# A macaron block on eight cores: new homes for attention buffers, the last rotation on GpSimd, spare matmuls between two stages

**Profiler page.** The page is one execution under the profiler, slowest core; times in us unless marked ns, Lnnn a source line. Parts: engine busy times, 40 slices in busy tenths (PEclk is TensorE's granted clock), DMA queues, the critical chain, the costliest instruction groups (busy, mean ns, idle before and its releaser), DMA issues.

```text
span 557.4 us, 8570 instructions; the slowest of 8 cores (551.8 to 557.4 us)
## 1 busy us (share of the span) xinstructions
PE 514.9 (92%) x2874; PEld 338.9 (61%) x2874; DVE 441.8 (79%) x1262; ACT 257.0 (46%) x593; POOL 190.3 (34%) x244
## 2 busy tenths in 40 slices
PE   2889999999967899999999999999999799999997
PEld 1568888888845454444444444444344678788885
DVE  5597998887867978899999988898413789787865
ACT  4430352422324147687878786878556331213000
POOL 7111445181786435242424313131105031302111
PEclk9998999999968569899999999999969999999999
DMA  7710206058665657071916161014200220201010
GB/s 201 204 39 1 76 20 208 1 148 158 204 172 94 195 90 116 18 119 22 192 27 111 32 106 22 2 23 102 67 11 1 62 78 1 76 1 38 2 47 29
DMA packets 28844, 43.41 MB, mean 78 GB/s; under 512 B 4280, under 2 KB 20512, under 8 KB 28032
## 3 DMA queue, kind: packets, MB, share of 16 engines
q1 hardware_dynamic: 28416, 42.76, 32.7%
q0 software_dynamic: 384, 0.10, 0.1%
HBM read 25.58 MB, written 16.91 MB: 76 GB/s over the span
## 4 chain that ended last, share of the span: by engine, by line
PE 66%; DVE 18%; POOL 4%; issue 3%; DMA 3%; ACT 2%; SPq 2%; POOLq 0%; DVEq 0%
PE ps_upper L497 20%; PE ps_lower L497 14%; PE ps_upper L1372 10%; DVE ps_lower L1233 9%; PE ps_upper L1356 9%; PE ps_lower L1342 7%; DMA rawE<-in_L_ffn_We_dram 2%; POOL Qop L1156 2%; ACT W L1297 1%; PE ps_lower L485 1%; PE ps_lower L1452 1%; PE ps_upper L485 1%; DVE mx L1233 1%; POOL V L1179 1%; DVE rot L906 1%
## 5 line engine op out<-in xcount | busy, mean ns | idle before, releaser
L1233 DVE CUSTOM_DVE_ANT_0 ps_lower<-ps_lower,mask 128x128 f32<-128x128 f32 (+7 forms) x256 | 187.0, 787 | 29.0 <-PE ps_lower L1342 27.7
L1297 ACT ACTIVATE W<-ps_upper 128x512 f32<-128x512 f32 (+3 forms) x384 | 160.5, 499 | 57.9 <-PE ps_upper L1356 57.1
L1342 PE MATMUL ps_lower<-Kop,Qop 64*128 64x512 f32 (+2 forms) x384 | 113.4, 412 | 12.6 <-DVE mx L1233 10.4
L1356 PE MATMUL ps_upper<-Qop,Kop 64*128 64x512 f32 (+2 forms) x384 | 116.4, 431 | 1.0 <-ACT W L1297 0.4
L1216 POOL TENSOR_SCALAR_AFFINE_SELECT W<-W 128x512 f32<-128x512 f32 x64 | 40.6, 635 | 166.7 <-ACT W L1297 166.7
L497 PE MATMUL ps_lower<-We,xTa 128*128 128x512 f32 x384 | 97.4, 410 | 0.0
L1356 PEld LDWEIGHTS ps_upper<-Qop,Kop 64*128 64x128 f32 x384 | 59.7, 192 | 56.9 <-ACT W L1297 44.9
L497 PE MATMUL ps_upper<-We,xTc 128*128 128x512 f32 x384 | 92.8, 398 | 0.0
L497 PEld LDWEIGHTS ps_lower<-We,xTa 128*128 128x128 f32 x384 | 74.1, 196 | 17.2
L1372 PE MATMUL ps_upper<-W,V 128*32 128x512 f32 (+3 forms) x768 | 82.9, 522 | 0.8
L1342 PEld LDWEIGHTS ps_lower<-Kop,Qop 64*128 64x128 f32 x384 | 62.1, 199 | 35.3 <-DVE mx L1233 28.3
(11 more groups left out here) (144 smaller groups left out, 569.6 us busy)
## 6 DMA issues: line engine op xcount, KB each, us to landing
q_split<-part SPq DMA_DIRECT2D x16, 256.0 KB, 3.1
k_split<-part SPq DMA_DIRECT2D x16, 256.0 KB, 3.2
Qop<-q_split SPq DMA_DIRECT2D x16, 256.0 KB, 5.7
Kop<-k_split SPq DMA_DIRECT2D x16, 256.0 KB, 7.3
rawE<-in_L_ffn_We_dram SPq DMA_DIRECT2D x8, 256.0 KB, 6.7
x<-acca SPq DMA_DIRECT2D x4, 512.0 KB, 3.0
v<-V SPq DMA_DIRECT2D x4, 512.0 KB, 4.1
Qop<-q_split SPq DMA_DIRECT2D x16, 128.0 KB, 6.2
```

The source lines that it names most:

```text
L1233: dve.tensor_tensor_reduce(tile, tile, m.mask[:, S - w:S], 1.0, LOWEST, ALU.add, ALU.max, m.mx[:, column:column + 1]).then_inc(s.maxed, 1)
L1297: act.activation(m.W[r % SLOTS][:, HEADS[h], c0:512], self.small_bank("score", row * HG + h)[:, c0:512], ACT.Exp, scale=float(DK) ** -0.5) ...
L1342: ins = pe.matmul(s.psM[:, to:to + cols], m.Q[n][half_of(h), item // HALF, h % PAIRS, qt % 4 * P:(qt % 4 + 1) * P], m.K[n][half_of(h), h % ...
L1356: pe.matmul(self.small_bank("score", row)[:, c:512], K[half_of(head), head % PAIRS, kt * P:(kt + 1) * P], Q[half_of(head), j, head % PAIRS ...
```

**Old kernel.**

| what | before |
|---|---|
| time, median of 3 runs | 559.33 us (558.78 to 560.37) |
| the profiled execution's own time | 559.09 us |
| its span, slowest core (core 2) | 557.4 us |
| spans of all cores | 551.8 to 557.4 us |
| PE busy | 514.9 us (92%) |
| DVE busy | 441.8 us (79%) |
| ACT busy | 257.0 us (46%) |
| POOL busy | 190.3 us (34%) |
| mean granted clock, core 2 | 0.951 |
| moved by DMA | 43.41 MB, mean 78 GB/s |

**Reference program.**

```python
x = x + 0.5 * ffn(layernorm(x), Wg, We, be)
x = x + attn(layernorm(x), Wq, bq, Wk, bk, Wv, bv, Wo, bo, positions)
x = x + 0.5 * ffn(layernorm(x), Wg, We, be)

def ffn(h):                                   # top 2 of 8 experts
    probs = softmax(h @ Wg)
    top_vals, top_idx = top_k(probs, 2)
    gates = top_vals / sum(top_vals)
    return sum(gates * (h @ We + be)[top_idx])

def attn(h):                                  # causal, with rotary positions
    Q, K, V = rope(h @ Wq.T + bq), rope(h @ Wk.T + bk), h @ Wv.T + bv
    scores = where(causal, Q @ K.T / sqrt(16), -1e9)
    return (softmax(scores) @ V) @ Wo.T + bo
```

**Modification.** Buffers of phase b get other homes: the exponentials W0 to W3 move to memory that is free earlier, the query and key operands of groups 3 and 4 to where raw, rotated and split values of phase a lie, and phase c's X, OT, attn and aT go there too. `fill` holds 26 maxima where it held 24, its tail stages stand at other places, projections are cut into halves, and 21 spare matmuls (`FILLERS`) stand at four places. The last unit's query rotation and query low part go from DVE to POOL; its key rotation is cut in two, and all splits of the last unit are set behind score rows of group 0. The last unit's stores come after group 2's loads, group 4's loads after group 2's first maxima, and the waits follow the new homes.

```diff
--- before.py
+++ after.py
@@ -103,7 +103,7 @@
 BANKS = 4
 HALF = MT // 2
 CARRY = 4
-FILL = [*range(HALF), "turn", *range(HALF, MT - 2 * CARRY)]
+FILL = [*range(HALF), "turn", *range(HALF, HALF + 10)]
 
 
 QUERY_TILES = (0, 3, 1, 2)
@@ -150,8 +150,8 @@
 
 
 
-FIRST = ("mssmssmmmmwsmsswsmsosswwtsmmmmsmsssmmmmwwmmsmsmsmm"
-         "ssmmsssmossswsmssmssssmmsstwwssmmsswwssmmswsmssmss")
+FIRST = ("wwmsmssssmmssmsosmwmmmtmmmsmmsssmmswmsmsmmmsssmwm"
+         "sswsssommssswssmmswtsssmssmswssmswmssswsmmsswssms")
 STEADY = ("mssmsssmsmswwtsmsmsmommmssmmswwsmssmmmmsssmwsmms"
           "wssomsmsswtssmmswssmssmsswssmsmswsssmwsssmmwsmss")
 LAST = ("sswsmswosmmsssmswssstwwsssssssssw"
@@ -174,10 +174,13 @@
 
 
 
-TAIL_AT = {"stats": 0, "norm": 3, "hi": 7, "out_q": 8, "out_k": 8, "lo": 8, "out_v": 9, "turn": 10, "rs": 10,
-           "project_q": 12, "group_1": 13, "rotate_q": 13, "project_k": 14, "rotate_k": 14, "hi_q": 15,
-           "project_v": 15, "lo_q": 17, "lo_k": 18, "hi_k": 21}
-
+TAIL_AT = {"stats": 0, "rs": 0, "group_1": 0, "norm": 3, "turn": 11, "hi": 11, "lo": 12, "project_q0": 16, "project_q1": 16,
+           "out_q": 16, "project_k0": 19, "rotate_q": 19, "out_k": 20, "project_k1": 21, "project_v0": 23, "project_v1": 25,
+           "out_v": 25, "spread_v": 25}
+
+
+FILLERS = {4: 9, 8: 7, 11: 3, 12: 2}
+SPARE = {21: 1, 22: 3, 24: 1, 26: 2, 27: 2, 28: 1, 62: 1, 64: 1, 66: 1}
 
 
 N_STAGES = {"attend0": 0, "turn0": 0, "turn1": 6, "turn2": 7, "turn3": 9, "attend1": 10, "attend2": 13,
@@ -186,9 +189,6 @@
 V_STAGES = {"turn": 7, "hi": 14, "lo": 15, "router": 16, "logits": 19, "gates": 28, "first0": 30, "top": 34,
             "logits_out": 41, "acc": 46, "gap": 48, "bias": 48, "gates_out": 50, "first1": 50}
 N_START, V_START = (23, 75), (83,)
-
-
-SPARE = {21: 1, 22: 3, 24: 1, 26: 2, 27: 2, 28: 1}
 
 
 class Kernel:
@@ -261,11 +261,15 @@
             m.K.append(arena.take(f"Kop{len(m.K)}", [P, PAIRS, S], FR))
 
 
+        weights = lambda arena, n: arena.take(f"W{n}", [P, HG, 512])
+        with_ones = lambda arena, n: arena.take(f"V1{n}", [P, KT, HG, 2 * DK])
+        sums = lambda arena, n: arena.take(f"O{n}", [P, S])
         at, b, c0 = (Arena(nc, keep.at) for _ in range(3))
         m.rawE = at.take("rawE", [P, KC, E * D])
         m.rawsq = at.take("rawsq", [P, 4, KC, D])
         operands(b)
         m.Vraw = b.take("Vraw", [P, KT, D])
+        m.W = [weights(b, 0)]
         c.xT = [turned_parts(c0, f"xTc{h}") for h in range(2)]
         c.odd, c.acc = ([token_tiles(c0, f"{n}{h}") for h in range(2)] for n in ("oddc", "accc"))
         assert at.at <= c0.at and b.at <= c0.at
@@ -283,23 +287,18 @@
         m.qkv = {n: square(at, n) for n in ("Wq", "Wk", "Wv")}
         m.cos, m.sin = at.take("cos", [P, S]), at.take("sin", [P, S])
         m.xn2 = token_tiles(at, "xn2")
-        operands(b)
-        operands(b)
-        c.X = [token_tiles(c0, f"Xc{h}") for h in range(2)]
-        self.sums = H * (DK + 1)
-        self.whole, self.rest = self.sums // P, self.sums % P
-        m.OT = [c0.take(f"OT{h}", [P, self.whole + 1, UNIT]) for h in range(2)]
-        m.attn = token_tiles(c0, "attn")
-        m.aT = turned_parts(c0, "aT")
-        assert at.at == b.at == c0.at
+        m.W += [weights(b, n) for n in (1, 2)]
+        m.V1 = [with_ones(b, g) for g in range(2)]
+        m.O = [sums(b, n) for n in (1, 0)][::-1]
+        assert at.at == b.at
 
         at, b = Arena(nc, at.at), Arena(nc, at.at)
         a.odd.append(token_tiles(at, "odda1"))
         a.acc.append(token_tiles(at, "acca1"))
-        m.V1 = [b.take(f"V1{g}", [P, KT, HG, 2 * DK]) for g in range(2)]
+        m.W.append(weights(b, 3))
         assert at.at == b.at
 
-        at, b = Arena(nc, at.at), Arena(nc, at.at)
+        at, b, c0 = (Arena(nc, at.at) for _ in range(3))
         m.raw = [[at.take(f"raw{t}{e}", [P, UNIT]) for e in range(2)] for t in range(2)]
         m.prod = [[at.take(f"prod{t}{n}", [P, UNIT]) for n in range(2)] for t in range(2)]
         m.rot = [[at.take(f"rot{t}{e}", [P, UNIT]) for e in range(2)] for t in range(2)]
@@ -310,10 +309,17 @@
         m.be_parts = [start.take(f"be_part{k}", [E, D], FR) for k in range(2)]
         assert start.at <= at.at
         a.xn = token_tiles(at, "xna")
-        m.W = [b.take(f"W{n}", [P, HG, 512]) for n in range(SLOTS)]
-        m.O = [b.take(f"O{n}", [P, S]) for n in range(2)]
-        c.xn = token_tiles(b, "xnc")
-        assert b.at <= at.at
+        operands(b)
+        operands(b)
+        c.X = [token_tiles(c0, f"Xc{h}") for h in range(2)]
+        self.sums = H * (DK + 1)
+        self.whole, self.rest = self.sums // P, self.sums % P
+        m.OT = [c0.take(f"OT{h}", [P, self.whole + 1, UNIT]) for h in range(2)]
+        m.attn = token_tiles(c0, "attn")
+        m.aT = turned_parts(c0, "aT")
+        assert b.at == c0.at
+        c.xn = token_tiles(c0, "xnc")
+        assert c0.at <= at.at
 
         psum = lambda n: self.ctx.enter_context(nc.psum_tensor(n, [P, BANKS, 512], F32))
         m.ps = [psum("ps_lower"), psum("ps_upper")]
@@ -730,21 +736,21 @@
                     pe.wait_ge(s.v_out, 2 * p - 1 + pair)
                 self.turn(pe, s, s.ln2.xn, 2 + pair, pair, s.turned2)
 
-        def project(p, t):
+        def project(p, t, ends=(0, 1)):
             if p == 0:
                 pe.wait_ge(w.squares_ready, len(self.SQUARES))
             if t == 0:
                 pe.wait_ge(s.hi2, 2 * p + 2)
                 pe.wait_ge(s.lo2, 2 * p + 2)
-            for e in range(2):
+            for e in ends:
                 if t == 1:
                     pe.wait_ge(s.qk_out, p * 4 + e + 1)
                 W = w.square[("Wq", "Wk")[t]]
                 self.three(pe, s.psW[:, 2 + e, :], lambda a, k: W[a][:, k, e:D:2],
                            lambda a, k: m.x2T[a][:, k, :]).then_inc(s.qk_ready, 1)
 
-        def project_v(p):
-            for pair in range(2):
+        def project_v(p, pairs=(0, 1)):
+            for pair in pairs:
                 pe.wait_ge(s.qk_out, p * 4 + 3 + pair)
                 for i in range(2):
                     t = 2 * pair + i
@@ -753,8 +759,10 @@
                                      lambda a, k: w.square["Wv"][a][:, k, :])
                 ins.then_inc(s.v_ready, 1)
 
+        halves = {f"project_{n}{e}": lambda p, t=t, e=e: project(p, t, (e,)) for t, n in enumerate("qk") for e in range(2)}
         return {"turn": turn, "project_q": lambda p: project(p, 0), "project_k": lambda p: project(p, 1),
-                "project_v": project_v}
+                "project_v": project_v, **halves, "project_v0": lambda p: project_v(p, (0,)),
+                "project_v1": lambda p: project_v(p, (1,))}
 
     def pe_step_a(self, pe, u):
         s, tail = self.a, self.pe_tail(pe)
@@ -889,14 +897,14 @@
             for stage in ("out_k", "hi_q", "out_v", "hi_k"):
                 tail[stage](p)
 
-    def rotate(self, eng, own, t, p, signal):
+    def rotate(self, eng, own, t, p, signal, halves=(0, 1)):
 
         m, s = self.mem, self.a
         at = slice(p % 2 * UNIT, (p % 2 + 1) * UNIT)
         if p == 0:
             eng.wait_ge(s.consts, self.CONSTS)
         eng.wait_ge(s.qk_out, p * 4 + 2 * t + 2)
-        for e in range(2):
+        for e in halves:
             own.done(eng.tensor_tensor(m.prod[t][0][:], m.raw[t][0][:], (m.cos, m.sin)[e][:, at], ALU.mult))
             own.done(eng.tensor_tensor(m.prod[t][1][:], m.raw[t][1][:], (m.sin, m.cos)[e][:, at], ALU.mult))
             own.wait()
@@ -919,6 +927,10 @@
     def pool_tail(self, pool, own):
         s = self.a
         return {"rs": lambda p: self.pool_rs(pool, s.ln2, own, p),
+                "rotate_q": lambda p: self.rotate(pool, own, 0, p, s.rot_q),
+                "rotate_k0": lambda p: self.rotate(pool, own, 1, p, s.rot_k, (0,)),
+                "rotate_k1": lambda p: self.rotate(pool, own, 1, p, s.rot_k, (1,)),
+                "lo_q": lambda p: self.split_lo(pool, 0, p),
                 "rotate_k": lambda p: self.rotate(pool, own, 1, p, s.rot_k),
                 "lo_k": lambda p: self.split_lo(pool, 1, p)}
 
@@ -1016,12 +1028,13 @@
             self.dve_combine(dve, s, own, u, 3, 0)
             self.dve_combine(dve, s, own, u, 3, 1)
 
-    def fill(self, tail, maximum, turn):
+    def fill(self, tail, maximum, turn, filler=lambda n: None):
 
         for place, item in enumerate(FILL):
             for stage, at in TAIL_AT.items():
                 if at == place and stage in tail:
                     tail[stage](UNITS - 1)
+            filler(FILLERS.get(place, 0))
             if item == "turn":
                 turn(0, 0)
             else:
@@ -1073,8 +1086,9 @@
         s = self.b
         place = s.place_of[piece]
         if place == 0:
+            pe.wait_ge(self.a.acc_set, 2 * UNITS)
+        if place == 2:
             pe.wait_ge(self.a.v_out, 2 * UNITS)
-            pe.wait_ge(self.a.acc_set, 2 * UNITS)
         if place >= 3:
             kind, n = s.small[place - 3]
```

(119 more changed lines are left out.)

**Estimate beforehand.** The prediction took the passage from last projection to group 0's scores to be bound by DVE and PE in turn, not DMA. It summed 8.5 + 3 - 2 = 9.5 us, so 559.3 becomes about 550 us, range 543.5 to 557.5 us.

**Outcome.** The edit saved 2.3% of the run time.

The changed kernel takes 547.02 us (median of 5 runs), the kernel before 559.97 us beside it: a ratio of 0.9766, 95% interval 0.9734 to 0.9798, so 13 us or 2.3% faster.

What follows compares the result with a forecast made beforehand.

Steps and rivals of the forecast that it cites:

- the work taken off VectorE: Last projection to group 0's scores: query rotation and low part, 5.1 + 3.4 us, leave DVE for POOL; 8.5 us gained.
- Spare matmuls give back about 3 us through the clock: Passage, half clock at 180 to 204 us: if the 21 spare matmuls keep PE's clock up, about 3 us return.
- Two microseconds lost in the first group of attention to a busier GpSimd: Group 0: POOL's rotation delays diagonal selects, and ScalarE's high parts wait for rotations amid the exponentials; 2 us lost.
- some 8.5 us for each rotation: POOL's estimated work per moved rotation, at 1.3 us a step; the second lies between group 0's diagonal selects.
- the wait that the new homes take away from the first exponentials: First exponentials no longer wait for the rotations, so the maxima may run through; no size of its own.
- The way to the other side: Group 0: POOL falls behind, ScalarE and PE stall, clock stays at half; 562 us; slower by over 0.3%: 0.08.

**Why the prediction was right, and what it mis-sized.**

**Main cause.** The time fell from 559.97 to 547.02 us because the passage from the first maximum of attention to its first exponential fell from 33.4 to 23.5 us on the mean of the eight cores; all that follows is only moved ahead, and shortened by 2.5 us more. In the passage VectorE (the maxima, and before the change a rotation and a low part as well) and TensorE (projections, transposes and scores) wait for each other in turn; the change took work off the first and gave the second its full clock. No single part of the change did it. By mean span over the cores, which fell from 553.7 to 542.0 us, three parts nearly add up: with the 21 spare matmuls taken out the changed kernel was 3.3 us longer, with the query rotation and its low part back on VectorE 4.1 us longer, with both undone 6.9 us longer, and that last kernel, which has the new homes and the new order alone (and three spare matmuls in the last group of attention), was still 4.9 us shorter than the kernel before. The clock moves with each of them: a core spent 48 us at half clock on the mean before and 24 us after the change, 40 us with the spare matmuls taken out, 32 us with VectorE's work put back and 38 us with both undone.

**The passage was paced by VectorE and TensorE in turn, and the work taken off VectorE shortens it: right, but the term was twice too large.** The prediction read 5.1 us of rotation and 3.4 us of low part on the chain and counted all 8.5 us. Put back they cost 4.1 us, with the low part not between maxima, where it stood, but behind the fourth score row of the first group of attention. The chain gives what a piece took, not what the order around it can hide: the rotation is 3.9 us when GpSimd is idle and 5.1 us when GpSimd works beside it, and the low part at its later place cost nothing that can be told from the scatter (42.2 us from the first exponential to the end of that group, against 41.2 and 41.6). So part of what was put down to the move belongs to the order. And the rotation costs the passage more than its own 3.9 us, which grew by 4.9 us. Behind the thin stretch that the rotation left on TensorE the clock fell to half on all cores, and on core 0 the twelve matmuls of a value projection took 2.76 us for 1.62 us.

**Spare matmuls give back about 3 us through the clock: right in size, wrong in place.** The prediction argued from the half clock at 180 to 204 us, and put no row behind the size. That fall stayed: after the change a median core still had its clock at half from about 180 us on, for some 20 us. What went was an earlier fall, at 154 to 166 us, where projections and transposes stand on the chain: eight transposes and twelve matmuls took 1.02 and 3.06 us at 2.4 GHz and 1.90 and 5.30 us at 1.2 GHz with the spare matmuls taken out. The worth of the spare matmuls was 3.3 us in the changed kernel and 3.3 us when they alone were added to the kernel before. The Trainium skill, "TensorE: Matmul & The Clock Gate", section "What's actually happening", has the clock follow how busy TensorE has been recently. The trace agrees at the earlier fall: in the 6 us before it TensorE was busy for 2.38 us, and with spare matmuls, when the fall stayed out, for 4.92 us. At the later one the busy share does not decide it: TensorE was busy for 4.71 us at 172 to 178 us and the clock fell at 179 us all the same, and what brings that fall about stays open.

**Two microseconds lost in the first group of attention to a busier GpSimd: not seen.** That group did not grow but fell from 42.7 to 41.6 us. It has two maxima fewer, so a loss smaller than their work is not excluded. GpSimd's pieces of rotation lie between its selects without a pile-up: on core 0 TensorE waited 0.9 us for a select between 180 and 232 us in either kernel. The work was priced a little too high as well: some 8.5 us for each rotation, where six steps of 1.3 us are 7.8 us, and with both rotations put back to back into the passage they took 15.7 us together.

**What the prediction left out: homes and order.** It named the wait that the new homes take away from the first exponentials, but gave homes and order no term of their own, and they were worth 4.9 us with nothing else of the change, measured together. One part of them was measured by itself: with the first exponential made to wait for both rotations the changed kernel was 3.4 us longer, ScalarE waiting 5.8 us for GpSimd. How the rest divides among the later turn and projections, the projections cut into halves and the two maxima more was not taken apart, and neither was the clock's part in it.

So the sum of 9.5 us, for 550 us, came out 3.5 us short of the 13 us measured: 4 us too much for VectorE's work, 2 us too much for a loss that did not come, and no term for 5 us of order, which makes 12.5 us. That the forecast came within 3 us of the time is in part luck: one term was too large by about as much as the missing one was worth. The range of 543.5 to 557.5 us held the time. The way to the other side, GpSimd behind in the first group of attention and 562 us, did not come about.

**What to carry to other kernels.**

Where two stages overlap and two engines pace the passage in turn, look at both: at what stands on the slower one that another engine or a later place could take, and at the clock of the other, since a thin stretch ahead of the passage is paid for by the first dense one in it. The length of a block on the chain of waits is not what moving it gives: here 8.5 us stood on the chain and 4.1 us came with the move, since an order can hide a block at no cost, and a block can cost the other engine its clock on top. Put each part back alone, and all together, to see which parts add. Where eight cores scatter, the mean span over the cores is the steadier measure: single executions of the kernel before lay within 4.3 us by it and within 6.4 us by the slowest core's time.

**What the runs showed of the hardware.**

Two-input operations of VectorE stretch when GpSimd works beside them. On core 0 of the kernel before the same 128x512 step took 0.69 us with GpSimd idle and 1.80 us when it began just after a GpSimd product that started at 170.86 us:

```profile
168.83 0.69 DVE L906 TENSOR_TENSOR rot<-prod,prod 128x512 f32<-128x512 f32 x1
...
170.86 1.29 POOL L900 TENSOR_TENSOR prod<-raw,cos 128x512 f32<-128x512 f32 x1 [5.95 <-ACT raw L833]
170.89 1.80 DVE L906 TENSOR_TENSOR rot<-prod,prod 128x512 f32<-128x512 f32 x1
```

After the change a 128x16 step of VectorE, 0.174 us at the median, took 1.20 us beside a GpSimd product:

```profile
185.84 1.27 POOL L908 TENSOR_TENSOR prod<-raw,sin 128x512 f32<-128x512 f32 x1
185.94 1.20 DVE L1277 SCALAR_TENSOR_TENSOR NB<-mx,NB 128x16 fp32r<-128x16 f32 x1
```

The Trainium skill, "SBUF — State Buffer", section "Who interferes with whom", states that a VectorE instruction with two inputs in SBUF contends with a GpSimd instruction that reads SBUF, that the lock on the shared ports is exclusive, and that the order of issue decides which of the two waits. The trace agrees: GpSimd's product began 0.1 us earlier, and the step of 1.20 us ends at 187.14 us, just behind GpSimd's end at 187.11 us.

Keeping the clock up did not last. In the changed kernel the clock fell on every core between 179 and 181 us with the 21 spare matmuls, and between 180 and 185 us without them; in the kernel before it fell between 174 and 179 us, and with the spare matmuls added between 174 and 178 us. It was not tried what removes that fall.
